# Two attention layers in split float32r: other early transfers and orders, and operands moved in SBUF

### What does this kernel compute?

```python
# layer 0, per batch entry: x, ctx are 128 x 256
q, k, v = Wq^T x + bq, Wk^T ctx + bk, Wv^T ctx + bv        # 16 and 128 channels
x = v @ softmax(q^T k)^T + x
# two layers: 16 heads of 128, 128 keys and one bias key
h  = layer_norm(x) * scale + offset
qh, kh, vh = h @ wq + bq, ctx @ wk + bk, ctx @ wv + bv      # 256 x 2048 weights
kh, vh = concat(kh, bias_k), concat(vh, bias_v)
x = x + softmax(qh @ kh^T / sqrt(128)) @ vh @ wo + bo
# then the feed-forward part, 256 x 1024 and 1024 x 256
x = x + gelu(layer_norm(x) @ w_fc1 + b_fc1) @ w_fc2 + b_fc2
```

### What does the change do?

The context and the rows are issued by ScalarE's queue, ahead of everything else there, in place of a small transfer that nobody used; SyncE's queue has its first third in another order, with the store of the rows ahead of the third and fourth key piece. The rows are stored in 4 copies, not 16. The order lists of the engines are rewritten up to the first `values` steps. Three unused tiles of 384, 192 and 96 bytes per partition are put between the operand tiles, the unused 64-byte tile `touch` is dropped, `v` is allocated after `q`, and the split gelu output starts 192 bytes into the key tiles that it reuses.

```diff
-COPIES = 16
+COPIES = 4
...
-SLOTS = {"k": 3, "v": 2, "q": 2, "o": 3}
+SLOTS = {"k": 3, "q": 2, "v": 2, "o": 3}
+APART = 48
...
     "tensor": """
-        fill 6, context, l0_keys, fill 4, l0_values, l0_queries 0, l0_queries 1, k 0, l0_scores 0, l0_scores
-        1, k 1, k 2, k 3, l0_transposes 0, l0_transposes 1, k 4, l0_out 0, l0_out 1, k 5, k 6, k 7, norm_out
-        0 0, norm_out 0 1, v 0, v 1, q 0, q 1, v 2, scores 0, q 2, scores 1, q 3, v 3, k 8, scores 2,
-        transposes 0, v 4, values 0, q 4, k 9, q 5, scores 3, transposes 1, v 5, v 6, q 6, q 7, scores 4,
-        transposes 2, values 1, k 10, transposes 3, scores 5, v 7, values 2, outputs 0, outputs 1,
+        fill 9, l0_keys, l0_values, context, fill 3, l0_queries 0, l0_queries 1, k 0, l0_scores 0,
+        l0_scores 1, k 1, k 2, k 3, l0_transposes 0, l0_transposes 1, k 4, l0_out 0, l0_out 1, k 5,
+        k 6, k 7, norm_out 0 0, norm_out 0 1, v 0, v 1, q 0, q 1, v 2, scores 0, q 2, scores 1, q 3,
+        v 3, k 8, transposes 0, scores 2, v 4, q 4, k 9, scores 3, transposes 1, q 5, v 5, v 6,
+        scores 4, values 0, transposes 2, q 6, q 7, k 10, values 1, transposes 3, scores 5, v 7,
...
     "scalar": """
-        context, l0_keys, split_hi first 0, l0_values, l0_queries 0, l0_queries 1, split_hi first 1, k 0,
-        split_hi k 1, l0_exps 0, k 1, l0_exps 1, split_hi k 2, k 2, l0_transposes 0, split_hi k 3,
-        l0_transposes 1, k 3, k 4, split_hi v 0, k 5, k 6, split_hi q 0, k 7, norm_hi 0 0, norm_hi 0 1,
+        l0_keys, context, split_hi first 0, l0_values, l0_queries 0, l0_queries 1, split_hi first 1,
+        k 0, split_hi k 1, l0_exps 0, k 1, l0_exps 1, split_hi k 2, k 2, split_hi k 3, l0_transposes
+        0, l0_transposes 1, k 3, k 4, split_hi v 0, k 5, k 6, split_hi q 0, k 7, split_hi q 1,
...
     "gpsimd": """
-        split_lo first 0, rows, split_lo first 1, bq, split_lo k 3, rstd 0 0, rstd 0 1, split_lo q 0,
-        split_lo v 1, key_column 0, key_column 1, key_column 2, split_lo k 5, key_column 3, key_column 4,
+        rows, key_column 0, bq, key_column 1, rstd 0 0, rstd 0 1, key_column 2, key_column 3,
+        split_lo q 0, split_lo v 1, split_lo q 1, split_lo v 2, key_column 4, key_column 5, split_lo
...
     "sync": """
-        ctx, l0w, first, x, rows, load k 0, load k 1, load k 2, prm, store_rows, load k 3, load v 0, load q
-        0, load v 1, row 0, load q 1, load k 4, load k 5, row 1, load v 2, load q 2, load q 3, load v 3, row
+        l0w, first, x, load k 0, load k 1, store_rows, load k 2, load k 3, load q 0, prm, load v 0,
+        load q 1, load k 4, load v 1, load k 5, row 0, load v 2, load q 2, row 1, load q 3, load v
...
-        W = {kind: hi_lo(f"w{kind}", [P, n, PIECE]) for kind, n in SLOTS.items()}
+        W = {}
+        for kind, n in SLOTS.items():
+            if kind == "v":
+                sb("space_before_wv", [P, 2 * APART])
+            W[kind] = hi_lo(f"w{kind}", [P, n, PIECE])
...
+        sb("space_before_ctxT", [P, APART])
...
-        touch = sb("touch", [P, 16])
...
+        sb("space_before_cTs", [P, 24])
         cTs = hi_lo("cTs", [P, 2, GC])
...
-        gs = [t[:, 0:B, :] for t in W["k"]]
+        gs = [t.rearrange("p n f -> p (n f)")[:, APART:APART + B * F].rearrange("p (b f) -> p b f", b=B) for t in W["k"]]
...
-                act.dma_start(touch[:, :], w_all[1, 0, :, 0:16]).then_inc(touched, 16)
+                act.dma_start(cin[:, :, :], ctx_in.rearrange("b p d -> p b d")).then_inc(in_loaded["ctx"], 16)
+                act.dma_start(bias_rows, rows_all.rearrange("s (t f) -> s t f", t=2)).then_inc(in_loaded["rows"], 16)
```

More of the change, by code:

```diff
@@ L80 @@
[L80 to L88, removed]
-    "scalar": """
-        context, l0_keys, split_hi first 0, l0_values, l0_queries 0, l0_queries 1, split_hi first 1, k 0,
-        split_hi k 1, l0_exps 0, k 1, l0_exps 1, split_hi k 2, k 2, l0_transposes 0, split_hi k 3,
-        l0_transposes 1, k 3, k 4, split_hi v 0, k 5, k 6, split_hi q 0, k 7, norm_hi 0 0, norm_hi 0 1,
[L93 to L105, removed]
@@ L106 @@
-    "vector": """
[L107 to L121, removed]
@@ L122 @@
-    "gpsimd": """
-        split_lo first 0, rows, split_lo first 1, bq, split_lo k 3, rstd 0 0, rstd 0 1, split_lo q 0,
-        split_lo v 1, key_column 0, key_column 1, key_column 2, split_lo k 5, key_column 3, key_column 4,
[L125 to L129, removed]
@@ L130 @@
-    "sync": """
-        ctx, l0w, first, x, rows, load k 0, load k 1, load k 2, prm, store_rows, load k 3, load v 0, load q
-        0, load v 1, row 0, load q 1, load k 4, load k 5, row 1, load v 2, load q 2, load q 3, load v 3, row
-        2, load k 6, load o 0, load v 4, load q 4, row 3, load o 2, load o 3, load v 5, load o 1, load q 5,
-        row 4, row 5, bo, load o 6, load q 6, load k 7, row 6, load o 4, load v 6, load v 7, load q 7, row
-        7, load o 5, load o 7, load v 9, load v 8, fc1w""",
+        fill 9, l0_keys, l0_values, context, fill 3, l0_queries 0, l0_queries 1, k 0, l0_scores 0,
@@ new lines @@
+        l0_scores 1, k 1, k 2, k 3, l0_transposes 0, l0_transposes 1, k 4, l0_out 0, l0_out 1, k 5,
+        k 6, k 7, norm_out 0 0, norm_out 0 1, v 0, v 1, q 0, q 1, v 2, scores 0, q 2, scores 1, q 3,
+        v 3, k 8, transposes 0, scores 2, v 4, q 4, k 9, scores 3, transposes 1, q 5, v 5, v 6,
+        scores 4, values 0, transposes 2, q 6, q 7, k 10, values 1, transposes 3, scores 5, v 7,
+        values 2, outputs 0, outputs 1, transposes 4, scores 6, values 3, v 8, v 9, transposes 5,
+        scores 7, outputs 2, values 4, outputs 3, values 5, transposes 6, k 11, values 6, transposes
@@ new lines @@
+        7, outputs 4, values 7, outputs 5, outputs 6, v 10, outputs 7, k 12, norm_out 1 0, k 13,
+        norm_out 1 1, v 11, k 14, q 8, q 9, q 10, scores 8, k 15, q 11, scores 9, q 12, transposes
+        8, scores 10, q 13, v 12, transposes 9, scores 11, values 8, q 14, q 15, values 9,
+        transposes 10, scores 12, v 13, values 10, scores 13, transposes 11, outputs 8, values 11,
+        transposes 12, outputs 9, scores 14, v 14, outputs 10, scores 15, values 12, transposes 13,
+        outputs 11, values 13, transposes 14, v 15, outputs 12, values 14, transposes 15, outputs
@@ new lines @@
+        13, values 15, outputs 14, norm_out 2 0, outputs 15, fc1 0 0, fc1 0 1, norm_out 2 1, fc2 0 0
+        0, fc2 0 0 1, fc1 1 0, fc1 1 1, fc2 0 1 0, fc2 0 1 1, fc2 1 0 0, fc2 1 0 1, fc2 1 1 0, fc2 1
+        1 1""",
+    "scalar": """
+        l0_keys, context, split_hi first 0, l0_values, l0_queries 0, l0_queries 1, split_hi first 1,
+        k 0, split_hi k 1, l0_exps 0, k 1, l0_exps 1, split_hi k 2, k 2, split_hi k 3, l0_transposes
+        0, l0_transposes 1, k 3, k 4, split_hi v 0, k 5, k 6, split_hi q 0, k 7, split_hi q 1,
+        norm_hi 0 0, norm_hi 0 1, split_hi v 1, split_hi v 2, split_hi k 4, split_hi q 2, exps 0,
+        norm 0, exps 1, split_hi q 3, k 8, norm 1, split_hi k 5, split_hi v 3, exps 2, transposes 0,
+        k 9, split_hi o 0, exps 3, transposes 1, split_hi q 4, norm 2, split_hi o 2, split_hi k 6,
+        split_hi v 4, transposes 2, norm 3, exps 4, transposes 3, ctx_hi 0, ctx_hi 1, exps 5, norm
+        4, norm 5, split_hi o 1, transposes 4, k 10, split_hi v 5, exps 6, ctx_hi 2, split_hi q 5,
+        split_hi o 3, ctx_hi 3, exps 7, transposes 5, norm 6, ctx_hi 4, norm 7, transposes 6,
+        split_hi k 7, ctx_hi 5, transposes 7, split_hi o 4, ctx_hi 6, ctx_hi 7, k 11, k 12, norm_hi
+        1 0, k 13, norm_hi 1 1, split_hi v 6, split_hi o 6, k 14, split_hi q 6, split_hi v 7, exps
+        8, k 15, norm 8, exps 9, split_hi q 7, norm 9, transposes 8, exps 10, split_hi o 5,
+        transposes 9, exps 11, ctx_hi 8, norm 10, norm 11, transposes 10, exps 12, split_hi v 8,
+        norm 12, transposes 11, ctx_hi 9, ctx_hi 10, exps 13, transposes 12, ctx_hi 11, exps 14,
+        split_hi o 7, norm 13, norm 14, transposes 13, exps 15, ctx_hi 12, ctx_hi 13, transposes 14,
+        norm 15, transposes 15, ctx_hi 14, gelu_table, ctx_hi 15, gelu 0 0 0, gelu 0 0 1, split_hi v
+        9, gelu 0 1 0, gelu 0 1 1, gelu 1 0 0, gelu 1 0 1, gelu 1 1 0, gelu 1 1 1""",
@@ new lines @@
+    "vector": """
+        l0_keys, context, split_lo first 0, l0_queries 0, l0_queries 1, split_lo first 1, l0_max 0,
+        l0_max 1, split_lo k 1, l0_norm 0, l0_norm 1, split_lo k 2, split_lo k 3, l0_out 0, stats 0
+        0, l0_out 1, stats 0 1, xn 0 0, xn 0 1, split_lo v 0, norm_out 0 0, norm_out 0 1, v 0,
+        norm_lo 0 0, norm_lo 0 1, v 1, q 0, q 1, max 0, v 2, q 2, recip 0, max 1, q 3, v 3, split_lo
+        q 2, recip 1, max 2, v 4, q 4, max 3, q 5, v 5, recip 2, v 6, q 6, recip 3, max 4, values 0,
+        q 7, values 1, max 5, ctx_lo 0, recip 4, split_lo v 4, ctx_lo 1, recip 5, v 7, split_lo q 4,
+        values 2, max 6, values 3, ctx_lo 2, max 7, ctx_lo 3, recip 6, recip 7, values 4, v 8,
```

(34 more changed lines are left out.)

### Where does the old version spend its time?

The page is one execution under the profiler, slowest core; times in us unless marked ns, Lnnn a source line. Parts: engine busy times, 40 slices in busy tenths (PEclk is TensorE's granted clock), DMA queues, the critical chain, the costliest instruction groups (busy, mean ns, idle before and its releaser), DMA issues.

```text
span 158.7 us, 3316 instructions; the slowest of 8 cores (156.7 to 158.7 us)
## 1 busy us (share of the span) xinstructions
PE 153.0 (96%) x1174; PEld 145.8 (92%) x1174; DVE 102.3 (64%) x199; ACT 115.4 (73%) x314; POOL 67.6 (43%) x54
## 2 busy tenths in 40 slices
PE   7899969999999999999999999999999999999993
PEld 6599959899999899999999999999999999999992
DVE  0128768866876476946867773469755656777991
ACT  3259776858898998999983075989989898644440
POOL 1046044699500970086991315980600066021900
PEclk9999999999999999999999999999999999999999
DMA  4895699999597158994168200019400001500001
GB/s 110 141 319 115 109 344 215 347 337 325 160 349 182 35 233 204 309 293 156 18 137 341 105 0 4 0 30 365 139 0 0 6 2 43 221 0 4 0 0 66
DMA packets 8167, 22.88 MB, mean 144 GB/s; under 512 B 976, under 2 KB 2512, under 8 KB 8024
## 3 DMA queue, kind: packets, MB, share of 16 engines
q1 hardware_dynamic: 8008, 22.67, 46.6%
q10 hardware_dynamic: 144, 0.01, 0.1%
HBM read 22.15 MB, written 0.52 MB: 143 GB/s over the span
## 4 chain that ended last, share of the span: by engine, by line
PE 84%; DMA 10%; POOL 2%; ACT 1%; SPq 1%; issue 0%; DVE 0%
PE bank L426 24%; PE bank L579 14%; PE bank L414 14%; DMA raw<-w_all 10%; PE bank L545 9%; PE bank L569 9%; PE bank L556 5%; PE bank L606 4%; PE bank L614 4%; ACT wk_hi L642 1%; PE bank L527 1%; POOL wk_lo L290 1%; POOL v L378 1%; PE bank L520 1%; ACT qT L677 0%
## 5 line engine op out<-in xcount | busy, mean ns | idle before, releaser
L290 POOL TENSOR_TENSOR wo_lo<-raw,wo_hi 128x1024 fp32r<-128x1024 f32 x6 | 14.8, 2462 | 28.5 <-ACT wo_hi L642 28.5
L696 ACT ACTIVATE prob<-bank,nmax 128x129 f32<-128x129 f32 x64 | 22.8, 377 | 4.3 <-DVE nmax L831 4.0
L290 POOL TENSOR_TENSOR wk_lo<-raw,wk_hi 128x1024 fp32r<-128x1024 f32 (+1 forms) x7 | 14.5, 2068 | 16.3 <-ACT wk_hi L642 16.3
L703 ACT ACTIVATE prob<-prob,rinv 128x128 f32<-128x128 f32 x64 | 20.2, 416 | 0.6 <-DVE rinv L838 0.6
L823 DVE SCALAR_TENSOR_TENSOR qT<-bank,bq_scaled 128x512 f32<-128x512 f32 x16 | 11.0, 690 | 11.2 <-PE bank L426 11.2
L290 POOL TENSOR_TENSOR wv_lo<-raw,wv_hi 128x1024 fp32r<-128x1024 f32 x6 | 14.8, 2471 | 7.0 <-ACT wv_hi L642 7.0
L545 PE MATMUL bank<-kT,qT 128*128 128x129 f32 x128 | 16.9, 275 | 0.0
L569 PE MATMUL bank<-pT,v 128*128 128x128 f32 x128 | 16.9, 275 | 0.0
L831 DVE TENSOR_REDUCE nmax<-bank 128x2 f32<-128x258 f32 x32 | 12.9, 422 | 6.1 <-PE bank L545 5.8
L569 PEld LDWEIGHTS bank<-pT,v 128*128 128x128 f32 x128 | 15.8, 191 | 0.2
L854 DVE TENSOR_TENSOR cTs_lo<-cT,cTs_hi 128x512 fp32r<-128x512 f32 x16 | 13.1, 819 | 4.3 <-ACT cTs_hi L717 4.1
(11 more groups left out here) (103 smaller groups left out, 382.4 us busy)
## 6 DMA issues: line engine op xcount, KB each, us to landing
raw<-w_all SPq DMA_DIRECT2D x33, 512.0 KB, 6.3
bv_less_bias_v<-bv_less_bias_v_rows SPq DMA_DIRECT2D x8, 256.0 KB, 6.9
v<-fc_in SPq DMA_DIRECT2D x1, 1024.0 KB, 4.7
raw<-w_all SPq DMA_DIRECT2D x2, 256.0 KB, 7.7
bo_rows<-bo_all SPq DMA_DIRECT2D x1, 384.0 KB, 7.4
cin<-ctx_in SPq DMA_DIRECT2D x1, 256.0 KB, 3.8
x<-x_in SPq DMA_DIRECT2D x1, 256.0 KB, 8.0
bv_less_bias_v_rows<-v SPq DMA_DIRECT2D x1, 256.0 KB
```

What stands on the lines that cost most here:

```text
L290: eng.tensor_tensor(w_lo, src, w_hi.bitcast(f32), ALU.subtract).then_inc(lo_count((kind, n))[0], 1)
L696: last = act.activation(prob[:, u % 2, h, :], score_ps[half][:, j * TS:(j + 1) * TS], ACT.Exp, bias=nmax[:, u % 2, half, j:j + 1], accum_o ...
L703: last = act.activation(prob[:, u % 2, h, 0:P], prob[:, u % 2, h, 0:P], ACT.Copy, scale=rinv[:, u % 2, h:h + 1])
```

### What were the times without the change?

| what | value |
|---|---|
| time, median of 3 runs | 160.35 us (159.92 to 161.49) |
| span of the profiled execution, slowest core | 158.7 us |
| spans of the 8 cores in it | 156.7 to 158.7 us |
| TensorE busy | 153.0 us (96%) |
| TensorE idle with a releaser | 1.4, 1.0 and 0.6 us |
| ScalarE busy | 115.4 us (73%) |
| VectorE busy | 102.3 us (64%) |
| GpSimd busy | 67.6 us (43%) |
| DMA, mean over the span | 144 GB/s |
| 512 KB weight pieces | 33, 6.3 us from issue to landing |
| granted TensorE clock, slowest core | 1.000 |

### What was expected?

The prediction took TensorE's own instructions to bound the kernel from about 23 us on. Its terms, -1.4 - 0.3 - 0.9 + 0.3 = -2.3 us from 160.35 us, gave 158.0 us, range 156.2 to 160.2.

### Did it help?

The kernel now needs 11.7% more time.

| | before | after |
|---|---|---|
| time, median | 160.35 us | 179.84 us |
| ratio, 95% interval | | 1.117 (1.112 to 1.123) |
| span, slowest core | 158.7 us | 177.5 us |
| spans of the 8 cores | 156.7 to 158.7 us | 163.6 to 177.5 us |
| TensorE busy | 153.0 us (96%) | 158.8 us (89%) |

The change makes the kernel 11.7% slower. The kernel before ran beside every other kernel on the same chip, with medians of 160.4 to 161.6 us, and each ratio is against that.

What follows compares the result with a forecast made beforehand.

Steps and rivals of the forecast that it cites:

- 0.3 us for the rewritten lists: At 50 to 60 us ScalarE is nearly full, so an earlier TensorE may wait for exponentials or copies: 0.3 us back.
- strongest rival: Rewritten orders and VectorE's three more splits put 0.5 to 1 us waits between 35 and 60 us: 162 us; slower, chance 0.09.
- The start: Near 23 us: rows subtracted first and fourth key piece issued earlier remove TensorE's wait, -1.4 us; earlier first transfers, -0.3 us.
- the stretch: From about 23 us to the end, where TensorE's own instructions make up nearly the whole chain; to start 0.3 us sooner.
- the 1.7 counted: The gain counted for the start: 1.4 us from TensorE's vanished wait and 0.3 us from earlier first transfers.
- The products: In TensorE's chain, with k and q at 114 ns, outputs 119 and fc2 120 a product: shorter products, -0.9 us.

### Why was the prediction wrong?

The prediction was 158.0 us, in a range of 156.2 to 160.2 us; the measured 179.84 us is on the other side.

**The main cause: the number of copies was never priced.** The prediction took the smaller store of the bias rows (4 copies in DRAM, not 16) for free and did not look at how the rows are read back; that step failed. With 4 copies the source of each row load begins with a dimension of 4, and for microseconds on end the DMA runs at a busy share of 0.25 to 0.28 and 94 to 114 GB/s, the share that 4 engines of 16 come to. The runs that bear on it:

- The changed kernel, with the same 4 copies and bytes and only the two dimensions of the source exchanged so that it begins with 32, took 167.8 us, 12.3 us less (ratio 1.041 rather than 1.117). A load of 512 KB issued right behind the fourth row took 9 us, not 13.70.
- The changed kernel with 16 copies again took 173 us (ratio 1.075), 6.7 us less.
- The kernel before with 4 copies and nothing else became 6.5 us slower (ratio 1.041), and the quarter share appears there also.
- The pages count 736 packets under 512 bytes for the changed kernel and 832 for either of its two variants above; for the kernel before they count 976, and 880 with 4 copies. Each difference of 96 is 8 row loads times 12, as 12 engines fewer in each row load would give if every engine adds one small packet to a transfer. The one 8 KB transfer on queue q10 of the kernel before fits that: it counts 144 packets for its 128 pieces of 64 bytes, 16 more.

The first of these comes closest to isolating the four engines: nothing but the order of two dimensions differs, and 12.3 us go. It changes also which copy each partition reads, but the quarter share and the packet counts speak for the engines. The constant by itself is worth 6.5 to 6.7 us in both orders of the work, since 16 copies cost the changed kernel something of their own that 4 do not; what that is stays open. At the fourth row the loss can be read off: the row landed 13.2 us after its issue with the 4 in front and 8.2 us with the 32, and the weight load behind it 13.70 and 9 us. So both come some 5 us later. That the weight load's parts on the four engines wait there behind the row is an inference from these times. The bandwidth alone does not tell the two cases apart, since with the 32 in front the DMA also moved only 120 GB/s for a while (56 to 58 us), but at a share of 1.09, on all its engines. How the 12.3 us divide over the 8 rows was not measured. The runs have three values at the head of the source: with 4 the share was 0.25 to 0.28 for microseconds on end, and with 16 or 32 each row load counts 12 small packets more. A reader who asks of a changed constant "where else does it stand?" finds it at the head of an access pattern.

**The second cause: 0.3 us for the rewritten lists was far too small.** With the rows read as 32 times 4, the kernel with the new engine lists stood at ratio 1.041 and the one with the old lists at 0.989, so the lists cost 5%, some 8 us. The prediction's strongest rival named them, but as waits at several steps that add up to 162 us, and laid them to VectorE's extra splits and a full ScalarE. One thing they did is a mechanism that it did not have: GpSimd runs three splits back to back where VectorE subtracts the first layer norm's remainder, and those two subtractions took 4.95 us together, not 0.75. TensorE idled for 3.7 us, and its granted clock was 0.60 at 30 to 35 us; the next 16 products took 3.78 us, 236 ns apiece, against 118 ns in the kernel before (36 products in 4.24 us). The granted clock was 0.50 over those 3.78 us and 1.00 over the 4.24, and the slower pace costs 1.9 us more. But giving two of the splits back to VectorE made the subtractions short on all 8 cores and gained nothing (ratio 1.041 again). The slowest core then waited for a weight load that landed at 58.2 us; without that edit its chain went through another weight load, which landed at 58.6 us. TensorE reached the next wait sooner, and the loads came no sooner. Which lines of the lists hold the loads back was not isolated. What the traces show is that the queue of the loads waited 26.2 us for GpSimd's splits of key pieces with the new lists and 9.4 us with the old.

**The start: the mechanism was right, its size was read from one core, and its gain was lost on the way.** The prediction let a 1.4 us wait of TensorE, for ScalarE behind the fourth key piece, vanish and the stretch begin 0.3 us sooner. The wait is gone, and the first layer norm's transposes stand at 24.72 us on the slowest core, 3.0 us before their old 27.69; over the 8 cores the lead is 1.3 to 3.0 us. It was still 2.5 us when the first query product began (28.44 us, not 30.89). The stretched subtractions took it back. They began 0.2 us after GpSimd's split, and VectorE had just stood 1.2 us waiting for the first row, which landed at 27.67 us; that an earlier row would have let them through first is an inference. With the old lists and the rows read as 32 times 4 the lead was 0.2 to 2.5 us over the cores, and the gain beyond that of the tile spacing 1.0 us, not the 1.7 counted. The kernel before had the 1.4 us wait on two of its 8 cores, and on two others none at all.

**The products gained about what was counted for them.** The prediction counts 0.9 us for shorter products. No run shows why moved tiles should give that term; what the runs showed in its place is the spacing as a whole, with which alone the kernel before gained 0.8 us (ratio 0.995, interval 0.992 to 0.998). Output products came to 114 ns from 119, those of k and q stayed at 114, and fc2 went from 120 to 118 only, a third of the way to the 114 of the others.

Laid end to end, each step a ratio times 160.35 us, the runs go from the kernel before to the changed one: -0.8 us for the spacing, -1.0 for the early transfers and the smaller store, +8.3 for the lists, +12.3 for the four-engine reading, together +18.8 us, the 1.117 measured. The sum comes out by construction; the sizes hold for this order of steps. By another, the constant is 6.7 us and everything else 12.1.

### What carries over to other kernels?

When a constant that counts copies, chunks or repeats changes, look for it at the head of an access pattern: here a 4 at the head went with a DMA share of 0.25 to 0.28, and a 32 in its place took 12.3 us off. The sign of it in this case was a busy share that stayed at a simple fraction of 1 while everything waited (0.26 at 64 to 66 us). In a kernel whose TensorE has hardly any idle time (busy for 153.0 of 158.7 us before), judge a rewritten order by what it holds up: a split put off holds a slot and every load behind it (the queue waited 26.2 us for such splits here, and 9.4 with the old lists), and removing one wait of TensorE gained nothing while a later load arrived no sooner (ratio 1.041 with the wait and without).

### What did the runs show of the hardware that was not expected?

- A copy whose source begins with a dimension of 4 ran at a DMA share of 0.25 to 0.28 and 94 to 114 GB/s; with the dimension of 32 first, the share was 0.85 to 1.10 at 54 to 60 us, while the fourth row was in flight, at 120 to 372 GB/s, and the row landed 8.2 us after its issue rather than 13.2.
- VectorE's subtraction of two SBUF tiles of 128x256 took 0.42 us alone and up to 2.56 us while GpSimd ran a split of 2.4 to 2.5 us. On the slowest core each stretched subtraction ended 0.28 us after a split of GpSimd had ended.
- In the changed kernel the length went with which of the two started first. One core's subtractions began at 27.84 us, 0.6 us before GpSimd's split, and took 0.75 us together; that core's span was 163.6 us. On the other seven the split began first, by 0.1 to 1.0 us, and the two took 4.15 to 5.00 us; their spans were 169.3 to 177.5 us, though other waits differ between the cores as well.
- The change of the constant from 16 to 4 cost 6.5 us in the old order of the work and 6.7 us in the new one; the order of two dimensions in the source of the same 4-copy load was worth 12.3 us.
